# Last front unit of shared work laid between the last attention batches, attention normalised tile by tile, two batches of result rows on PE

## The chip, the cores and the metric

One core of one Trainium2 chip runs the whole program. The metric is the device time of one execution in microseconds (us); lower is better.

## The reference

The input x has 8 batches of 512 tokens of width 128. It is normalised over its width (xn). Two branches read xn and are added to x:

```python
q, k, v = mlp(xn, "q"), mlp(xn, "k"), mlp(xn, "v")      # gelu(xn W1 + b1) W2 + b2
scores = einsum('bid,bjd->bij', q, k) / scale * tril     # no softmax
attn = layernorm(scores @ v) * ln_w + ln_b
shared = geglu(xn @ Ws1 + bs1) @ Ws2 + bs2               # 512 hidden columns, halved by geglu
routed = sum over the top 2 of 12 experts of w_e * (geglu(xn @ We1[e] + be1[e]) @ We2[e] + be2[e])
out = x + attn + shared + routed
```

## The kernel before

The engines' programs are written out by hand: every engine has its own ordered list of instructions, and they meet only at semaphores. The 4096 tokens are 32 tiles of 128 (four to a batch, TPB = 4). There are these stages.

**Front (0 to 64 us).** x is loaded and normalised, transposed into xT_hi and xT_lo (a number split in two parts, so that three products of the fast kind make one exact enough), q, k and v are made, and the routing is computed. GpSimd (POOL) pushes each token's row twice into slot_x with 64 indirect DMAs (line 370), sorted by expert. SyncE (SP) waits for all of them (line 318) before it loads rows of slots (`load_rows`, line 308).

**Shared work, front part (64 to 85 us).** A unit is the shared branch of one batch. `shared_up(b, c)` on PE makes a gate half and a value half, three matmuls each (lines 939 to 941, 128x512), for c = 0, 1; `shared_gate` on ACT (line 489) takes the gelu; `shared_product` on DVE (line 725) multiplies; `shared_down(b)` on PE (line 1067, 8 small products, 16 instructions) makes the result and `add_shared(b)` on DVE (line 745) adds it to x_all. AHEAD = 5 units (batches 0 to 4) run here, units 5 to 7 at the end of the kernel.

**Attention (82 to 118 us).** The causal product has no softmax, so it is linear: each batch has `diag` (L1076, own-tile scores), `keys` (L1083, transposed keys), `states` (L1090, sums of key times value), and `attend` (L1099 and L1101). DVE masks the scores (`scores_diag`, L752) and sums the states (`states_out`, L761 to L765); ACT copies (`keys_out` L496, `attention_out` L500, which writes o_all over qT_all). The loop over b issues states(b), diag and keys of b + 2, and attend(b). attend(b) waits for states_out(b). DVE also takes statistics of each finished batch (`attention_stats`, L770) and, for batches 0 to 3 in the pass b = 5, `attention_moments(0)` (L590 to L598). In the pass b = 6 ACT and DVE split the first expert tile's weights (`weight_high` L521, `weight_low` L858), in the pass b = 7 PE transposes its rows (`slot_transposes`, L1121), ACT and DVE split them (`rows_high` L525, `rows_low` L863).

**Experts (118 to 286 us).** 43 expert tiles of 256 slots each. In tile j PE issues, for c = 0, 1, 2: `expert_up(j, c)` (six matmuls of 128x256, L939 to L941, into one of the four banks UP_BANKS), after c = 0 the transposes of tile j + 1, and `expert_down(j - 1, c)` (L1148, four instructions). expert_up(j, 0) waits for e_lo, that is for weight_low(j) and rows_low(j) of DVE:

```python
                if c == 0:
                    pe.wait_ge(e_lo, 2 * j + 2)
```

ACT has weight_high(j + 1), gelu of c = 0 (`expert_gate`, L532), rows_high(j + 1), `weigh_rows(j - 2)` (L538), two more gelus. DVE has expert_rows(j - 2) (L877, adds the bias; waits for expert_down), weight_low(j + 1), `expert_act(j, 0)` (L869), rows_low(j + 1), two more expert_act. POOL writes the weighed rows to `result` by two indirect DMAs for a tile (`scatter_rows`, L376).

The attention's layernorm is laid into these tiles by tables that are keyed by j. At the end of the tiles 2, 5, 8, 11, 14, 17, 20 and 23 ACT normalises one batch, four instructions of 128x128 in a row (`attention_normal`, L506). One tile later DVE runs `add_attention` (L784, times ln_w, then L787, into x_all), two tiles later `add_bias` (L740). Both stand behind expert_act(j, 2). SHIFT_AT and MOMENTS_AT say in which tiles the small statistics are made; POOL takes the root (`c_root_of`, L383, 2.9 us).

**End (286 to 312.6 us).** PE makes the shared units 5 to 7. SP waits until the last scatters have landed (L328), loads the results of all batches in the order LOADS (L330, 512 KB each) and stores the sums in the order STORES (L336, 256 KB each). For the batches in SUMS = (0, 2, 4) PE sums x_all and two result rows by products with the identity (`sum_first` L1187, `sum_rows` L1193), ACT copies the sum back (`sum_out`, L570); for the other five DVE adds (`add_experts`, L920). SUMMED holds the count of DVE's adds to x_all after which a batch may be stored.

## Time and profile before

| | |
|---|---|
| median of 3 runs | 311.82 us (311.73 to 313.17) |
| the profiled execution, own time | 314.37 us |
| its span | 312.6 us |
| mean granted clock of TensorE | 0.989 |
| PE busy | 297.0 us (95%) |
| PE weight load busy | 271.3 us (87%) |
| DVE busy | 233.8 us (75%) |
| ACT busy | 202.1 us (65%) |
| POOL busy | 164.4 us (53%) |
| bytes moved by DMA | 59.85 MB, 191 GB/s over the span |

The span is that of the one profiled execution, from its first to its last instruction; its own time has 1.77 us around it. Matmuls overlap each other by about two fifths, so a PE that is counted busy is not idle, but it need not be at its peak. L numbers are lines of the kernel before.

### The profile page before, as it was taken

The numbers are of one execution on the slowest core, as the hardware profiler recorded it, in microseconds if no ns is written. First come the engines' busy times: TensorE is split into PE (matmuls) and PEld (weight loads), VectorE is DVE, ScalarE is ACT, GpSimd is POOL, SyncE is SP. The second block draws the span as 40 slices with busy tenths as digits, with TensorE's granted clock in tenths as the row PEclk, the third lists the DMA queues.
The fourth block names the chain that finished last, engine by engine and source line by source line (L and its number), as shares of the span: only waits on it lengthen the run. The fifth ranks groups of instructions, "written<-read, shape, count | busy, mean of one in ns | idle before, by whom it ended". The sixth has DMA issues, their size and how long they took to land.

```text
span 312.6 us, 6976 instructions
## 1 busy us (share of the span) xinstructions
PE 297.0 (95%) x2229; PEld 271.3 (87%) x2229; DVE 233.8 (75%) x675; ACT 202.1 (65%) x450; POOL 164.4 (53%) x170
## 2 busy tenths in 40 slices
PE   8899899999999879999999999999999999999994
PEld 8677677689999879999989989989999999998861
DVE  4998975786456655897797797887977777774582
ACT  3687688542223316978888888789788887785402
POOL 3658877777777230285455454544654445556100
PEclk9999999999999969999999999999999999999999
DMA  7914643113569320377876866866787877741598
GB/s 210 299 58 127 188 160 120 52 63 102 159 187 362 94 68 2 118 220 235 251 229 208 266 199 212 266 200 224 250 269 253 270 259 243 238 119 54 175 389 260
DMA packets 40532, 59.85 MB, mean 191 GB/s; under 512 B 5360, under 2 KB 24432, under 8 KB 40272
## 3 DMA queue, kind: packets, MB, share of 16 engines
q1 hardware_dynamic: 35696, 49.44, 51.5%
q0 software_dynamic: 4800, 9.97, 8.9%
q8 instruction: 17, 0.28, 0.3%
q14 instruction: 19, 0.16, 0.2%
HBM read 45.24 MB, written 15.17 MB: 193 GB/s over the span
## 4 chain that ended last, share of the span: by engine, by line
PE 62%; DVE 21%; ACT 8%; issue 5%; DMA 1%; POOL 1%; SPq 0%; DVEq 0%
PE bank L1148 10%; PE bank L939 9%; PE bank L940 8%; PE bank L941 8%; DVE xT_lo L858 5%; PE bank L1067 5%; DVE wide L869 4%; ACT qT_all L506 3%; PE bank L1099 3%; PE bank L1076 2%; PE bank L1005 2%; ACT xT_hi L521 2%; PE bank L1101 2%; DVE xT_lo L863 2%; PE bank L1121 2%
## 5 line engine op out<-in xcount | busy, mean ns | idle before, releaser
L376 POOL DMA_INDIRECT result<-h_sb,wide x86 | 84.3, 980 | 91.0 <-ACT h_sb L538 76.8
L939 PE MATMUL bank<-xT_hi 128*128 128x256 f32 x258 | 83.7, 324 | 4.4 <-DVE xT_lo L863 3.9
L1148 PE MATMUL bank<-down,wide 128*128 128x128 f32 x516 | 78.3, 275 | 0.2 <-DVE wide L869 0.2
L532 ACT ACTIVATE gate_sb<-bank,down 128x256 f32<-128x256 f32 x129 | 59.8, 471 | 23.8 <-PE bank L941 23.0
L370 POOL DMA_INDIRECT slot_x<-wide,slot x64 | 62.9, 983 | 22.1 <-issue 18.1
L869 DVE SCALAR_TENSOR_TENSOR wide<-bank,down,gate_sb 128x256 f32<-128x256 f32 x129 | 60.2, 478 | 17.9 <-ACT gate_sb L532 16.0
L941 PE MATMUL bank<-xT_hi,xT_lo 128*128 128x256 f32 x258 | 72.9, 282 | 0.0
L940 PE MATMUL bank<-xT_lo,xT_hi 128*128 128x256 f32 x258 | 72.8, 282 | 0.0
L1148 PEld LDWEIGHTS bank<-down,wide 128*128 128x128 f32 x516 | 68.1, 191 | 0.4 <-DVE wide L869 0.4
L939 PEld LDWEIGHTS bank<-xT_hi 128*128 128x128 f32 x258 | 49.3, 191 | 7.7 <-DVE xT_lo L863 7.7
L858 DVE TENSOR_TENSOR xT_lo<-up,xT_hi 128x768 fp32r<-128x768 f32 x43 | 41.0, 953 | 14.2 <-ACT xT_hi L521 14.2
L940 PEld LDWEIGHTS bank<-xT_lo,xT_hi 128*128 128x128 f32 x258 | 49.2, 191 | 0.0
L941 PEld LDWEIGHTS bank<-xT_hi,xT_lo 128*128 128x128 f32 x258 | 48.7, 189 | 0.0
L521 ACT ACTIVATE xT_hi<-up 128x768 fp32r<-128x768 f32 x43 | 36.0, 838 | 0.0
L538 ACT ACTIVATE h_sb<-h_sb,wide 128x128 f32<-128x128 f32 x86 | 29.8, 397 | 7.5 <-DVE h_sb L877 7.5
L489 ACT ACTIVATE gate_sb<-bank,bcol 128x512 f32<-128x512 f32 x16 | 11.0, 688 | 17.5 <-PE bank L941 17.5
L435 ACT ACTIVATE h_sb<-bank,bcol 128x512 f32<-128x512 f32 x24 | 16.3, 688 | 9.3 <-PE bank L1005 8.9
L877 DVE TENSOR_TENSOR h_sb<-bank,down 128x256 f32<-128x256 f32 x43 | 17.8, 415 | 1.1 <-PE bank L1148 1.1
L725 DVE SCALAR_TENSOR_TENSOR shared_act<-bank,bcol,gate_sb 128x512 f32<-128x512 f32 x16 | 11.8, 750 | 8.6 <-ACT gate_sb L489 8.5
L863 DVE TENSOR_TENSOR xT_lo<-bank,xT_hi 128x256 fp32r<-128x256 f32 x43 | 17.8, 413 | 0.0
L525 ACT ACTIVATE xT_hi<-bank 128x256 fp32r<-128x256 f32 x43 | 16.2, 376 | 1.1 <-PE bank L1121 1.1
L1121 PE MATMUL bank<-cst,wide 128*128 128x128 f32 x86 | 16.6, 275 | 0.0
(127 smaller groups left out, 498.8 us busy)
## 6 DMA issues: line engine op xcount, KB each, us to landing
up<-in_expert SPq DMA_DIRECT2D x43, 384.0 KB, 3.4
down<-in_expert SPq DMA_DIRECT2D x43, 259.0 KB, 3.6
wide<-slot_x SPq DMA_DIRECT2D x43, 132.0 KB
wide<-result SPq DMA_DIRECT2D x8, 512.0 KB, 6.9
out<-x_all SPq DMA_DIRECT2D x8, 256.0 KB, 2.9
slot_x<-in_pads SPq DMA_DIRECT2D x12, 132.0 KB
x_all<-in_x SPq DMA_DIRECT2D x3, 512.0 KB, 6.2
wide<-wide SPq DMA_DIRECT2D x3, 512.0 KB, 3.8
```

The costliest lines, as they stand in the source:

```text
L370: nc.gpsimd.indirect_dma_start(slot_x, bass.IndirectOffsetOnAxis(ap=slot[:, k, t:t + 1], axis=0), wide[k][:, t, :], None).then_inc(pushed[ ...
L376: nc.gpsimd.indirect_dma_start(result, bass.IndirectOffsetOnAxis(ap=xs_sb[j % ROW_RING][:, s, D:D + 1].bitcast(u32), axis=0), ys_sb[:, j % ...
L521: nc.scalar.activation(e1_hi[j % 2], e1_sb[k][:, :], ACT.Copy).then_inc(e_whi, 1)
L532: nc.scalar.activation(egate[:, m % 4, :], bank[UP_BANKS[m % 4]][:, 0:SLOTS], ACT.Gelu, bias=e2_sb[j % WEIGHT_RING][:, CR + c:CR + c + 1]) ...
L538: last = nc.scalar.activation(ys_sb[:, j % RESULT_RING, n, :], ys_sb[:, j % RESULT_RING, n, :], ACT.Copy, scale=xs_sb[j % ROW_RING][:, n, ...
L858: nc.vector.tensor_tensor(e1_lo[j % 2], e1_sb[j % WEIGHT_RING][:, :], e1_hi[j % 2].bitcast(fp32), ALU.subtract).then_inc(e_lo, 1)
L863: nc.vector.tensor_tensor(xsT_lo[j % 2], bank[2][:, 0:SLOTS], xsT_hi[j % 2].bitcast(fp32), ALU.subtract).then_inc(e_lo, 1)
L869: nc.vector.scalar_tensor_tensor(eact[:, j % 2, c, :], bank[UP_BANKS[m % 4]][:, SLOTS:2 * SLOTS], e2_sb[j % WEIGHT_RING][:, c:c + 1], egat ...
L939: mm(dst, w_high, x_high, start=True, stop=False)
L940: mm(dst, w_high, x_low, start=False, stop=False)
L941: return mm(dst, w_low, x_high, start=False, stop=True)
L1148: last = mm(bank[u][:, s * D:(s + 1) * D], eact[:, u, c, s * P:(s + 1) * P], e2_sb[j % WEIGHT_RING][:, W_DOWN + c * D:W_DOWN + (c + 1) * D ...
```

## The change

PE, ACT and DVE get a new order in four places. (1) Unit 4 leaves the front part: shared_up(4, 0) stands between states(6) and attend(6), shared_up(4, 1) and the first transposes between states(7) and attend(7), and shared_down(4) behind attend(7). Its banks change (`shared_banks`, `down_bank`), and the waits of the first expert_up on c_out fall away. attention_moments(0) moves from the attention to expert tile 0, attention_stats(6) behind rows_low(0), weight_high(0) one pass earlier. (2) ACT normalises one tile in each of the expert tiles 3 to 34, between expert_gate(j, 1) and expert_gate(j, 2); add_attention comes every fourth tile (7, 11, ... 35), add_bias two tiles later. (3) DVE issues expert_rows(j - 1) behind expert_act(j, 1) in place of expert_rows(j - 2) ahead of the tile; ACT issues weigh_rows(40) ahead of the last tile's first gelu. (4) At the end PE sums the batches 0 and 4, DVE the other six; loads, stores and counts are reordered.

```diff
 STATS_AT = {1: 7}
-MOMENTS_AT = {2: 1}
-SHIFT_AT = {1: 0, 5: 1}
-NORMAL_AT = {2: 0, 5: 1, 8: 2, 11: 3, 14: 4, 17: 5, 20: 6, 23: 7}
-ADD_AT = {j + 1: b for j, b in NORMAL_AT.items()}
-BIAS_AT = {j + 2: b for j, b in NORMAL_AT.items()}
+MOMENTS_AT = {0: 0, 3: 1}
+SHIFT_AT = {2: 0, 8: 1}
+NORMAL_FROM = 3
+ADD_AT = {NORMAL_FROM + (b + 1) * TPB: b for b in range(BATCH)}
+BIAS_AT = {j + 2: b for j, b in ADD_AT.items()}
 EARLIER = AHEAD + 2 * BATCH
-SUMMED = {1: EARLIER + 4, 3: EARLIER + 7, 5: EARLIER + 9, 6: EARLIER + 11, 7: EARLIER + 13}
-SUMS = (0, 2, 4)
+SUMMED = {1: EARLIER + 3, 2: EARLIER + 6, 3: EARLIER + 9, 5: EARLIER + 11, 6: EARLIER + 13, 7: EARLIER + 15}
+SUMS = (0, 4)
 SUM_BANK = 4
-LOADS = (1, 0, 3, 2, 5, 4, 6, 7)
-STORES = (1, 3, 0, 5, 2, 6, 4, 7)
+LOADS = (1, 2, 0, 3, 4, 5, 6, 7)
+STORES = (1, 2, 0, 3, 5, 4, 6, 7)
 C_ID = 0
...
     return GROUPS[g][0] + GROUPS[g][1]
+def shared_banks(b, c):
+    if b < AHEAD - 1:
+        return bank[4 + c], bank[c]
+    if b == AHEAD - 1:
+        return bank[4 + 2 * c], bank[5 + 2 * c]
+    return bank[4 + c], bank[6 + c]
+def down_bank(b):
+    if b < AHEAD - 1:
+        return bank[2 + b % 2]
+    return bank[3 - max(0, b - AHEAD) % 2]
 def over_tiles(ap):
...
             act.wait_ge(d_act, n - CS + 1)
-        nc.scalar.activation(gate_sb[:, c, :], bank[4 + c][:, :], ACT.Gelu,
+        nc.scalar.activation(gate_sb[:, c, :], shared_banks(b, c)[0][:, :], ACT.Gelu,
                              bias=bcol[:, B_S1 + CS + c:B_S1 + CS + c + 1]).then_inc(d_gate, 1)
...
         nc.scalar.activation(batch(o_all, b), bank[at][:, :].rearrange("p (t d) -> p t d", d=D), ACT.Copy).then_inc(c_out, 1)
-    def attention_normal(b):
-        n = [b in s for s in SETS].index(True)
+    def attention_normal(t):
+        n = [t // TPB in s for s in SETS].index(True)
         act.wait_ge(c_shift, n + 1)
-        for t in range(b * TPB, (b + 1) * TPB):
-            last = nc.scalar.activation(o_all[:, t, :], o_all[:, t, :], ACT.Identity, bias=shift[:, t:t + 1],
-                                        scale=rstd[:, t:t + 1])
-        last.then_inc(c_on, 1)
-    for b in range(AHEAD):
+        nc.scalar.activation(o_all[:, t, :], o_all[:, t, :], ACT.Identity, bias=shift[:, t:t + 1],
+                             scale=rstd[:, t:t + 1]).then_inc(c_on, 1)
+    for b in range(AHEAD - 1):
         for c in range(CS):
...
             keys_out(b + 2, PAIRS[(b + 2) % 3][1])
-        if b == BATCH - 2:
-            act.wait_ge(d_a, CS * AHEAD)
+        if b == BATCH - 3:
+            act.wait_ge(d_a, CS * (AHEAD - 1))
             weight_high(0)
-        if b == BATCH - 1:
+        elif b == BATCH - 2:
+            shared_gate(AHEAD - 1, 0)
+        elif b == BATCH - 1:
+            shared_gate(AHEAD - 1, 1)
             rows_high(0)
...
             weight_high(j + 1)
+        if j + 1 == EXPERT_TILES:
+            weigh_rows(j - 2)
         expert_gate(j, 0)
...
             rows_high(j + 1)
-        if j >= 2:
-            weigh_rows(j - 2)
-        if j + 1 == EXPERT_TILES:
+            if j >= 2:
+                weigh_rows(j - 2)
+        else:
             weigh_rows(j - 1)
         expert_gate(j, 1)
+        if 0 <= j - NORMAL_FROM < TILES:
+            attention_normal(j - NORMAL_FROM)
         expert_gate(j, 2)
-        if j in NORMAL_AT:
-            attention_normal(NORMAL_AT[j])
     weigh_rows(EXPERT_TILES - 1)
...
         n = CS * b + c
-        at = c if b < AHEAD else 6 + c
         dve.wait_ge(d_a, n + 1)
...
             dve.wait_ge(d_y, b - 1)
-        nc.vector.scalar_tensor_tensor(shared_act[:, b % 2, c, :], bank[at][:, :], bcol[:, B_S1 + c:B_S1 + c + 1],
+        nc.vector.scalar_tensor_tensor(shared_act[:, b % 2, c, :], shared_banks(b, c)[1][:, :], bcol[:, B_S1 + c:B_S1 + c + 1],
                                        gate_sb[:, c, :], ALU.add, ALU.mult).then_inc(d_act, 1)
...
         added(b, nc.vector.tensor_tensor(batch(x_all, b), batch(x_all, b),
-                                         bank[2 + b % 2][:, :].rearrange("p (t d) -> p t d", d=D), ALU.add))
+                                         down_bank(b)[:, :].rearrange("p (t d) -> p t d", d=D), ALU.add))
     def scores_diag(b, at):
...
     def add_attention(b):
-        dve.wait_ge(c_on, b + 1)
+        dve.wait_ge(c_on, TPB * (b + 1))
         nc.vector.tensor_tensor(batch(o_all, b), batch(o_all, b), over_tiles(brow[:, R_LNW:R_LNW + D]), ALU.mult).then_inc(c_w, 1)
...
     dve.wait_ge(a_xn_act, BATCH)
-    for b in range(AHEAD):
+    for b in range(AHEAD - 1):
         shared_product(b, 0)
...
     scores_diag(0, 6)
-    add_shared(AHEAD - 1)
+    add_shared(AHEAD - 2)
     scores_diag(1, 0)
...
         states_out(b, PAIRS[b % 3][0])
-        if b:
+        if 0 < b < BATCH - 1:
             attention_stats(b - 1)
...
             scores_diag(b + 2, PAIRS[(b + 2) % 3][0])
-        if b == 5:
-            attention_moments(0)
-        if b == BATCH - 2:
+        elif b == BATCH - 2:
             weight_low(0)
+            shared_product(AHEAD - 1, 0)
+        else:
+            shared_product(AHEAD - 1, 1)
     rows_low(0)
+    attention_stats(BATCH - 2)
     for j in range(EXPERT_TILES):
-        if j >= 2:
-            expert_rows(j - 2)
         if j + 1 < EXPERT_TILES:
...
             rows_low(j + 1)
-        if j + 1 == EXPERT_TILES:
+        else:
             expert_rows(j - 1)
         expert_act(j, 1)
+        if 0 < j < EXPERT_TILES - 1:
+            expert_rows(j - 1)
         expert_act(j, 2)
+        if j == 0:
+            add_shared(AHEAD - 1)
         if j in STATS_AT:
...
     for b in range(AHEAD, BATCH):
-        if b == BATCH - 1:
+        if b >= AHEAD + 2:
             add_shared(b - 2)
...
         shared_product(b, 1)
+    add_experts(1)
     add_shared(BATCH - 2)
-    add_experts(1)
+    add_experts(2)
     add_shared(BATCH - 1)
-    add_experts(3)
-    for b in range(AHEAD, BATCH):
+    for b in (3, 5, 6, 7):
         add_experts(b)
...
         n = CS * b + c
-        to = c if b < AHEAD else 6 + c
+        gate, to = shared_banks(b, c)
         at = slice(b * SEQ, (b + 1) * SEQ)
-        if b:
+        if b and b != AHEAD - 1:
             pe.wait_ge(d_gate, n - CS + 1)
         cols = slice(HS + c * P, HS + (c + 1) * P)
-        split_mm(bank[4 + c][:, :], ws1_hi[:, cols], ws1_lo[:, cols], xT_hi[:, at], xT_lo[:, at]).then_inc(d_g, 1)
-        if b:
+        split_mm(gate[:, :], ws1_hi[:, cols], ws1_lo[:, cols], xT_hi[:, at], xT_lo[:, at]).then_inc(d_g, 1)
+        if b == AHEAD - 1:
+            pe.wait_ge(c_out, BATCH - 2 + c)
+        elif b:
             pe.wait_ge(d_act, n - CS + 1)
         cols = slice(c * P, (c + 1) * P)
-        split_mm(bank[to][:, :], ws1_hi[:, cols], ws1_lo[:, cols], xT_hi[:, at], xT_lo[:, at]).then_inc(d_a, 1)
+        split_mm(to[:, :], ws1_hi[:, cols], ws1_lo[:, cols], xT_hi[:, at], xT_lo[:, at]).then_inc(d_a, 1)
     def shared_down(b):
...
             pe.wait_ge(b_v, BATCH)
-        elif b < AHEAD:
+        elif b < AHEAD - 1:
             pe.wait_ge(x_add, b - 1)
-        elif b == BATCH - 1:
-            pe.wait_ge(x_add, EARLIER + 1)
+        elif b < AHEAD + 1:
+            pe.wait_ge(x_add, b)
+        elif b > AHEAD + 1:
+            pe.wait_ge(x_add, EARLIER + b - AHEAD - 1)
         for t in range(TPB):
             for c in range(CS):
-                last = mm(bank[2 + b % 2][:, t * D:(t + 1) * D], shared_act[:, b % 2, c, t * P:(t + 1) * P], ws2_sb[:, c, :],
+                last = mm(down_bank(b)[:, t * D:(t + 1) * D], shared_act[:, b % 2, c, t * P:(t + 1) * P], ws2_sb[:, c, :],
                           start=(c == 0), stop=(c == CS - 1))
...
     pe.wait_ge(a_hi, BATCH)
-    for b in range(AHEAD):
+    for b in range(AHEAD - 1):
         for c in range(CS):
...
     keys(0, 7)
-    shared_down(AHEAD - 1)
+    shared_down(AHEAD - 2)
     diag(1, 0)
...
             pe.wait_ge(e_lo, 2 * j + 2)
-        if m == 1:
-            pe.wait_ge(c_out, 6)
-        elif m == 3:
-            pe.wait_ge(c_out, 7)
         if m >= 4:
...
             keys(b + 2, PAIRS[(b + 2) % 3][1])
-        if b == BATCH - 1:
-            pe.wait_ge(x_add, AHEAD)
+        elif b == BATCH - 2:
+            shared_up(AHEAD - 1, 0)
+        else:
+            shared_up(AHEAD - 1, 1)
+            pe.wait_ge(x_add, AHEAD - 1)
             slot_transposes(0)
         attend(b, PAIRS[b % 3][1])
+    shared_down(AHEAD - 1)
     for j in range(EXPERT_TILES - 1):
```

## Rows read from the trace of the kernel before

**Rows 1.** Windows of five stretches; busy us (instructions), PEclk, DMA share, GB/s

```profile
110.40:113.90 3.50, 3.46 (x22) 3.45 (x22) 1.62 (x5) 0.60 (x1) 2.16 (x1) 0.70 0.42 115
...
113.90:118.00 4.10, 3.49 (x17) 3.10 (x15) 1.98 (x8) 0.38 (x1) 0.00 (x0) 0.50 0.00 0
...
121.40:226.00 104.60, 100.74 (x835) 97.69 (x836) 89.26 (x194) 87.19 (x213) 51.92 (x51) 1.00 0.69 214
...
293.00:306.00 13.00, 13.00 (x67) 9.30 (x66) 9.26 (x15) 1.98 (x3) 0.00 (x0) 1.00 1.02 360
...
306.00:312.00 6.00, 2.00 (x5) 0.57 (x3) 0.94 (x2) 1.19 (x2) 0.00 (x0) 1.00 0.93 270
```

**Rows 2.** Timeline of PE, shared units 3 and 4; start, duration, engine, line, operation

```profile
73.16 0.48 PE L939 MATMUL bank<-xT_hi,ws_hi 128*128 128x512 f32 x1
...
75.98 1.95 PE L1067 MATMUL bank<-ws_sb,shared_act 128*128 128x128 f32 x16
...
77.68 0.48 PE L939 MATMUL bank<-xT_hi,ws_hi 128*128 128x512 f32 x1
```

**Rows 3.** Timeline of PE, last attention batches and first expert tiles; idle before in brackets

```profile
107.71 0.83 PE L1090 MATMUL bank<-v_all,s_all 128*128 128x128 f32 x6
...
110.44 0.71 PE L1099 MATMUL bank<-v_all,s_all 128*128 128x128 f32 x4 [1.90 <-DVE s_all L765]
...
114.90 1.22 PE L1099 MATMUL bank<-v_all,s_all 128*128 128x128 f32 x4 [0.61 <-DVE s_all L765]
...
117.91 0.56 PE L939 MATMUL bank<-xT_hi 128*128 128x256 f32 x1
...
121.39 0.39 PE L939 MATMUL bank<-xT_hi 128*128 128x256 f32 x1 [0.55 <-DVE xT_lo L863]
```

**Rows 4.** Timeline of SP's queue, first loads of slot rows

```profile
106.12 5.83 SPq L308 DMA_DIRECT2D wide<-slot_x  x6
```

**Rows 5.** DMA issues; count, KB each, us from issue to landing

```profile
up<-in_expert SPq DMA_DIRECT2D x43, 384.0 KB, 3.4
...
cst<-in_first SPq DMA_DIRECT2D x1, 70.0 KB, 2.5
```

**Rows 6.** Timeline of PE, starts of expert_up(j, 0) thirteen tiles apart, without attention work

```profile
233.05 0.36 PE L939 MATMUL bank<-xT_hi 128*128 128x256 f32 x1
...
281.13 0.36 PE L939 MATMUL bank<-xT_hi 128*128 128x256 f32 x1
```

**Rows 7.** Timelines of ACT and DVE in such a tile

```profile
232.89 0.47 ACT L532 ACTIVATE gate_sb<-bank,down 128x256 f32<-128x256 f32 x1 [0.68 <-PE bank L941]
...
231.71 0.41 DVE L863 TENSOR_TENSOR xT_lo<-bank,xT_hi 128x256 fp32r<-128x256 f32 x1
...
233.40 0.48 DVE L869 SCALAR_TENSOR_TENSOR wide<-bank,down,gate_sb 128x256 f32<-128x256 f32 x1 [0.67 <-ACT gate_sb L532]
```

**Rows 8.** Timelines of DVE, PE and ACT in a tile with add_attention, and attention_normal

```profile
182.22 0.68 DVE L784 TENSOR_TENSOR qT_all<-qT_all,brow 128x512 f32<-128x512 f32 x1
...
183.54 0.42 DVE L877 TENSOR_TENSOR h_sb<-bank,down 128x256 f32<-128x256 f32 x1
...
185.60 0.39 PE L939 MATMUL bank<-xT_hi 128*128 128x256 f32 x1
...
189.53 1.64 ACT L506 ACTIVATE qT_all<-qT_all,shift,rstd 128x128 f32<-128x128 f32 x4
```

**Rows 9.** Timeline of DVE, attention_moments(0) and what follows it

```profile
108.59 0.18 DVE L590 TENSOR_TENSOR mean<-stats 128x16 f32<-128x16 f32 x1
...
109.45 0.28 DVE L761 COPY s_all<-bank 128x128 f32<-128x128 f32 x1
```

**Rows 10.** Timelines of ACT and POOL, rows of the last expert tile

```profile
287.21 0.70 ACT L538 ACTIVATE h_sb<-h_sb,wide 128x128 f32<-128x128 f32 x2 [1.83 <-DVE h_sb L877]
...
288.56 0.96 POOL L376 DMA_INDIRECT result<-h_sb,wide  x1 [0.30 <-issue]
```

**Rows 11.** Timeline of PE, result rows of three batches at the end

```profile
302.69 5.31 PE L1193 MATMUL bank<-wide,cst 128*128 128x512 f32 x12
```

## Prediction

> **What bounds the kernel now.** I read four views, in this order. The windows by stage first: PE is busy nearly all the time, so only its idle time, its clock and its order can give anything. Two stretches stand out. In the last attention batches the granted clock is 0.70 and then 0.50, the lower of its two levels (1.2 GHz), and in the expert tiles up to 226 us PE has 3.9 us of idle time [rows 1]. The timeline of PE then shows what leads to it: attend(6) waits 1.90 us for DVE's states_out, the clock falls soon after, and attend(7) waits 0.61 us [rows 3]. The timelines of one expert tile show a plain tile at (281.13 - 233.05) / 13 = 3.70 us with nobody late [rows 6], against tiles where weight_low, behind add_attention or behind four attention_normal, comes late. Last the windows of the end: from 293 to 312 us the DMA engines are full, 360 GB/s x 13 us + 270 x 6 = 6.3 MB [rows 1], exactly the 8 loads of 0.524 MB and 8 stores of 0.262 MB. That stage is bound by bytes.
>
> **The change, part by part.**
>
> **1. Front part loses a unit.** One unit takes 77.68 - 73.16 = 4.52 us, 2.82 of it shared_up and 1.70 shared_down [rows 2]. POOL and SP do not follow: the pushes and the row loads keep their times. Everything on PE up to states(6) comes 4.52 us earlier: 107.71 becomes 103.19. **-4.52 us.**
>
> **2. The end of the attention.** Before, states(6) to the first expert_up took 117.91 - 107.71 = 10.20 us [rows 3]. 1.90 + 0.61 = 2.51 are waits. The slow clock cost 3.50 x 0.30 = 1.05 and 3.49 x 0.50 = 1.75 [rows 1], 2.80 together. The bare work is 4.89 us. After, unit 4 is added: 4.89 + 4.52 = 9.41. Is it free of waits? states(6) 103.19 to 103.87, gate half to 104.55, value half to 105.23 (its wait for attention_out(5), out at 104.0, is over). DVE meanwhile has no moments, 0.86 us [rows 9], between the mask and states_out, which ends at 105.0. So attend(6) runs 105.23 to 106.9, states(7) to 107.6, shared_up(4, 1) to 108.9 (attention_out(6) is out at 107.5); DVE has stats(5), weight_low(0) and a product before states_out(7), done at 108.6. Then the first transposes, attend(7) to 110.8 and shared_down(4) to 112.6. With no gap I take the clock to stay at its upper level (2.4 GHz) as everywhere else; if a gap of the size of 1.90 us remains, it falls. Row loads: the first is issued at 106.12 [rows 4]; a 70 KB load landed after 2.5 us, 384 KB ones after 3.4 [rows 5]; this one has 132 KB and is nearest to the first, so 108.6 to 109.5, and PE asks at 108.9. The cost lies between 0 and 0.6; I take 0. expert_up(0, 0) starts at 103.19 + 9.4 = 112.6 in place of 117.91 less 4.52 = 113.4: **-0.8 us.** The waits on c_out and the moved banks cost nothing: what they wait for ended over 1 us before.
>
> **3. First expert tile.** expert_up(1, 0) followed (0, 0) by 121.39 - 117.91 = 3.48 us, 0.55 of it a wait, because weight_high(1) stood behind attention_out(7) and DVE had everything after it [rows 3]. The bare work is three expert_up and two transposes. An expert_down is 0.45 of the 3.70, so 3.70 - 3 x 0.45 = 2.35. Now attention_out(7) ends at 111.4, a full shared_down earlier than the first tile: weight_high(1) 112.1, weight_low(1) 113.0, rows_low(1) 114.6, and PE comes at 112.6 + 2.35 = 114.9. **-1.1 us.**
>
> **4. Expert tiles.** From expert_up(1, 0) to expert_up(42, 0) are 41 tiles, 151.6 us of bare work. Before it took 281.13 - 121.39 = 159.7 [rows 3, 6]: 8.1 us of stalls, about 1.0 for each of 8 groups.
> ACT: a plain tile leaves 0.68 us idle before the third gelu [rows 7]. One normal step is 0.485 long and 0.385 in a run of four ((1.64 - 0.485) / 3) [rows 8]. It fits: 0, and the four in a row that made weight_high late are gone.
> DVE: add_attention is still one lump, 183.54 - 182.22 = 1.32 us. Its old chain to the next PE start was 185.60 - 182.22 = 3.38, with expert_rows (0.42, 0.34 as a step) in it [rows 8]; that moves ahead of expert_act(j, 2), so 3.04. In a plain tile PE starts at 233.05 and expert_act(j, 2) at 233.40; behind expert_rows, which waits for expert_down's end near 233.30, it ends at 234.05, 1.00 after PE's start [rows 6, 7]. 1.00 + 3.04 = 4.04 against 3.70: **0.34 us of stall in each of 8 tiles, 2.7 us.** Ends: 0, and 1.0 as now. add_bias (some 0.62) is hidden, since rows_low ends at 232.12, 0.93 ahead of PE [rows 6, 7]. In tile 0 add_shared(4) (0.6) and the moments (0.86) precede 3.04 - 1.32 = 1.72 of weight_low to rows_low: from 116.0 to 119.2, PE due at 118.6: 0.55. The other early statistics fit in the 0.93; the root on POOL is asked for two tiles later. Stalls after: 3.25. **-4.9 us.** Weights and rows arrive as in the plain stage, which already ran at 3.70.
>
> **5. Last tile.** POOL's last two scatters start at 288.56 with only their 0.30 of issue before them, while ACT had the rows at 287.21 + 0.70 = 287.91 [rows 10]: POOL had a queue, which began with weigh_rows(40), late behind a gelu. With that ahead of the gelu POOL starts 0.6 earlier and catches up. **-0.55 us** (0 to -0.65).
>
> **6. The end.** PE loses one batch of sums, 5.31 / 3 = 1.8 us of rows and half that of x_all [rows 11], 2.6 us; DVE gets two more adds of 0.7 and starts add_experts(1) 1.5 us earlier. But the same 6.3 MB pass through full DMA engines [rows 1]. **0**, with ends -2.1 (the last store issued that much earlier counts in full) and +0.6 (a store that comes late leaves a hole).
>
> Sum: 4.52 + 0.8 + 1.1 + 4.9 + 0.55 = 11.9 us. The profiled execution has a span of 312.6 and a time of 314.37, 2.55 above the median of 311.82; the same difference is taken from both: span 300.7, **median 299.9 us.**
>
> **Rivals.**
> A. DVE keeps the stalls. add_attention may lose 1.0 in each group as before, if DVE has not recovered from add_bias and the statistics. For it: DVE works 2.7 of 3.70 us in a plain tile, and 4.0 in one with the lump. Against: the tile after it is empty. 8 x (1.0 - 0.34) = 5.3 less gain: 305.1. Chance 0.10.
> B. A single step costs more than one in a run. By rows 0.485 - 0.385 = 0.10 us for each of 32, 3.2 us if ACT bounds: 303.1. For it speaks that ACT's tile has little idle time; against, that this 0.68 stands where the step is put. The Trainium skill, "VectorE: DVE Perf Modes", section "The TRN2 errata — SBUF-src ops pay a fixed extra latency per instruction", says that ScalarE too pays a fixed latency for each instruction that reads SBUF, and that many small tiles pay it each; its 224 + 128 cycles at 1.2 GHz would be 0.29 us, an estimate from that page, and the row's 0.485 decides. Chance 0.07.
> C. Rows land late. PE waits 0.6 us or a little more for the first transposes, and the clock may fall once more as it did after 1.90 us of gap: 0.6 plus up to 2.8 [rows 1, 3]: 300.5 to 303.3. Chance 0.08.
> D. Better than forecast: add_attention is absorbed (2.7), or the end gives 2.1. 297.2 to 297.8. For the end speaks that the last store waits for PE's last sum at 308.0 [rows 11]; against, the full engines. Chance 0.10.
> E. Slower than before: ACT becomes the bound. If attention_normal, in front of expert_gate(j, 2), delays that gelu by its full 0.485, and with it expert_act(j, 2) and weight_high(j + 2), 32 tiles lose 15.5 us on top of DVE's stalls, more than all that is gained: 311.8 - 11.9 + 15.5 = 315.4. It decides from 11.9 / 32 = 0.37 us of delay a tile, that is once ACT's idle 0.68 has shrunk to about 0.1 [rows 7, 8]. Chance 0.02.
> F. The change does not do what it says, unit 4 still runs after the attention's waits or a table is never met. The tables name tiles 3 to 37 and all are reached; chance 0.01, about 308.
>
> **How the numbers follow.** The forecast has the remaining 0.62: 299.9, its own range 298.5 to 302. The range 297.2 to 303.8 takes in B, C and D and leaves A, E, F and some tails, under 2 in 10. A measurement of this kernel can tell about 0.5% (1.6 us) from no change. Faster by more: all but E and part of A and F, 0.96; same 0.02; slower 0.02.
>
> **What would show it.** PE without idle brackets and with clock 1.00 from states(6) on; expert_up(0, 0) near 112.6; no wait of PE in tiles with a normal step, one of 0.3 us every fourth tile; expert_up(42, 0) near 269.7; POOL's last scatter begins 0.1 us after ACT's rows; the span from the first result load to the end 20.5 us as now. A wait of PE for slot rows, a clock below 1, or waits of 1.0 us in the expert tiles would prove it wrong.

## The result and the profile after

The changed kernel took **304.21 us** (median of 4 executions, 302.41 to 305.35), the one before 312.04 beside it on the same chip: ratio **0.9737** (0.9682 to 0.9793). It is faster, by less than forecast: 299.9 was predicted, 303.8 was the upper end of the range.

The profiled execution is the quickest of the four. Its time is 302.41 and its span 300.6, and 1.8 us lie between time and span in all executions below. The sum had come to a span of 300.7. The page of the changed kernel (header, the engines' busy times, and of the 40 slices PE, PEclk and DMA):

```profile
span 300.6 us, 6966 instructions
...
PE 288.5 (96%) x2223; PEld 266.3 (89%) x2223; DVE 235.8 (78%) x677; ACT 204.0 (68%) x449; POOL 168.7 (56%) x170
...
PE   8899899999999999999999999999999999999991
...
PEclk9999999999999999999999999999999999999998
DMA  7915644112559630588877778776778777731599
```

PE is still the bound. Its clock is full up to the last slice, where it has nothing more to do (its mean over the span is thus 0.996 even without a fall); before, it fell in the attention [rows 1]. The windows of the same kernel, by stage (busy us of each engine, PEclk, DMA share, GB/s):

```profile
102.00:113.00 11.00, 11.00 (x88) 10.44 (x87) 7.52 (x21) 5.07 (x9) 1.56 (x2) 1.00 0.32 86
...
126.00:222.00 96.00, 95.21 (x813) 94.07 (x812) 83.50 (x177) 85.70 (x202) 55.96 (x53) 1.00 0.78 246
...
281.00:294.00 13.00, 13.00 (x73) 9.62 (x71) 10.27 (x16) 2.09 (x4) 0.00 (x0) 1.00 0.98 346
294.00:300.60 6.60, 0.32 (x1) 0.00 (x0) 1.62 (x3) 0.60 (x1) 0.00 (x0) 0.83 0.92 271
```

The first line answers to the two attention windows of [rows 1]: PE busy for 11.00 of 11 us at full clock, where it had been at 0.70 and 0.50. In the expert tiles PE shows 0.8 us idle in 96, in place of 3.9 in 104.6. The end has the same full DMA engines. The timeline of PE from the last attention batches on answers to [rows 3]:

```profile
103.00 0.83 PE L1114 MATMUL bank<-v_all,s_all 128*128 128x128 f32 x6
...
106.62 0.83 PE L1114 MATMUL bank<-v_all,s_all 128*128 128x128 f32 x6
...
108.67 0.38 PE L1145 MATMUL bank<-cst,wide 128*128 128x128 f32 x2
108.89 0.61 PE L1123 MATMUL bank<-v_all,s_all 128*128 128x128 f32 x4
...
110.45 1.95 PE L1091 MATMUL bank<-ws_sb,shared_act 128*128 128x128 f32 x16
112.16 0.36 PE L959 MATMUL bank<-xT_hi 128*128 128x256 f32 x1
...
114.60 0.38 PE L959 MATMUL bank<-xT_hi 128*128 128x256 f32 x1
...
118.91 0.39 PE L959 MATMUL bank<-xT_hi 128*128 128x256 f32 x1 [0.35 <-DVE xT_lo L879]
```

states(6) at 103.00, the first transposes at 108.67 with no bracket, so the rows were there, shared_down(4) at 110.45, expert_up(0, 0) at 112.16. The waits of 1.90, 0.61 and 0.55 are gone. The one wait that is left is that of expert_up(2, 0), for what DVE has to do in its tile 0; from expert_up(1, 0) to there it is 118.91 - 114.60 = 4.31 us. The first line of PE in tile 42 starts at 270.02.

Then a tile with add_attention, in the timelines of DVE and PE, with the normal step of ACT in the tile before. This answers to [rows 8]:

```profile
142.14 0.68 DVE L800 TENSOR_TENSOR qT_all<-qT_all,brow 128x512 f32<-128x512 f32 x1
142.85 0.69 DVE L803 TENSOR_TENSOR x_all<-x_all,qT_all 128x512 f32<-128x512 f32 x1
143.46 0.95 DVE L874 TENSOR_TENSOR xT_lo<-up,xT_hi 128x768 fp32r<-128x768 f32 x1
...
144.73 0.41 DVE L879 TENSOR_TENSOR xT_lo<-bank,xT_hi 128x256 fp32r<-128x256 f32 x1
```

```profile
141.12 0.36 PE L959 MATMUL bank<-xT_hi 128*128 128x256 f32 x1
...
145.20 0.39 PE L959 MATMUL bank<-xT_hi 128*128 128x256 f32 x1
```

```profile
140.18 0.48 ACT L519 ACTIVATE qT_all<-qT_all,shift,rstd 128x128 f32<-128x128 f32 x1
140.96 0.47 ACT L544 ACTIVATE gate_sb<-bank,down 128x256 f32<-128x256 f32 x1 [0.30 <-PE bank L961]
```

ACT still has 0.30 us to spare behind the normal step, so that step is hidden. DVE's lump pushes rows_low to 144.73, and the next tile starts at 145.20, 4.08 after the last. All eight such tiles are 4.07 to 4.08 us long, the others from expert_up(2, 0) on 3.69 to 3.73. That is 0.37 us of stall each, where about 1.0 was lost before.

At the end, from the timelines of ACT and POOL (against [rows 10]) and of SP's queue:

```profile
276.10 0.70 ACT L550 ACTIVATE h_sb<-h_sb,wide 128x128 f32<-128x128 f32 x2 [1.84 <-DVE h_sb L893]
```

```profile
277.07 0.96 POOL L390 DMA_INDIRECT result<-h_sb,wide  x1 [0.59 <-ACT h_sb L550]
```

```profile
280.64 4.21 SPq L344 DMA_DIRECT2D wide<-result  x8
287.85 0.38 SPq L350 DMA_DIRECT2D out<-x_all  x1
```

POOL starts 277.07 - 276.80 = 0.27 us after ACT's rows and now waits for them, 0.65 before. First result load to end: 300.6 - 280.64 = 19.96 us, 20.5 before.

### The profile page after: what moved, and what is told of

Its sections match the earlier page's. It is cut to its first block, busy times and chain, and to the rows that moved or that the text cites. A ratio compares the mean times of both kernels' runs of the same rounds, so it can differ in the third digit from the quotient of the medians.

```text
span 300.6 us, 6966 instructions
## 1 busy us (share of the span) xinstructions
PE 288.5 (96%) x2223; PEld 266.3 (89%) x2223; DVE 235.8 (78%) x677; ACT 204.0 (68%) x449; POOL 168.7 (56%) x170
## 4 chain that ended last, share of the span: by engine, by line
PE 70%; DVE 19%; issue 5%; ACT 2%; POOL 1%; DMA 1%; DVEq 0%
PE bank L1168 15%; PE bank L959 11%; PE bank L960 10%; PE bank L961 10%; PE bank L1091 4%; DVE wide L885 3%; PE bank L1123 3%; PE bank L1145 2%; PE bank L1100 2%; PE bank L1025 2%; DVE x_all L803 2%; PE bank L1114 2%; PE bank L1125 2%; DVE x_all L940 2%; DVE qT_all L800 2%
## 5 line engine op out<-in xcount | busy, mean ns | idle before, releaser
L390 POOL DMA_INDIRECT result<-h_sb,wide x86 | 87.2, 1014 | 67.6 <-ACT h_sb L550 53.4
L544 ACT ACTIVATE gate_sb<-bank,down 128x256 f32<-128x256 f32 x129 | 61.0, 474 | 22.2 <-PE bank L961 21.5
L885 DVE SCALAR_TENSOR_TENSOR wide<-bank,down,gate_sb 128x256 f32<-128x256 f32 x129 | 61.7, 479 | 6.7 <-ACT gate_sb L544 4.9
```

The costliest lines, as they stand in the source:

```text
L390: nc.gpsimd.indirect_dma_start(result, bass.IndirectOffsetOnAxis(ap=xs_sb[j % ROW_RING][:, s, D:D + 1].bitcast(u32), axis=0), ys_sb[:, j % ...
L544: nc.scalar.activation(egate[:, m % 4, :], bank[UP_BANKS[m % 4]][:, 0:SLOTS], ACT.Gelu, bias=e2_sb[j % WEIGHT_RING][:, CR + c:CR + c + 1]) ...
L885: nc.vector.scalar_tensor_tensor(eact[:, j % 2, c, :], bank[UP_BANKS[m % 4]][:, SLOTS:2 * SLOTS], e2_sb[j % WEIGHT_RING][:, c:c + 1], egat ...
```

## The experiments

Every ratio is against the kernel before on the same chip. "Spans" are those of single executions of one kernel, with the granted clock as a mean over the span. Apart from products of zeros that are added or removed, all of these kernels do the whole work.

**1. The changed kernel and the kernel before, once more** (no edit). Was the distance between 300.6 and the median chance, and what do both kernels do in many executions?

> The changed kernel once more. Theory S (the steps of the prediction hold, and what separates its executions, 302.4 to 305.4 us, is TensorE's clock outside the changed stages): the span follows the granted clock, about span x (1 - clock): 300.6 at 0.996, 302 to 303.5 at 0.985 to 0.989, and a profile of a longer execution shows its stretch of 0.5 clock in the front part (0 to 64 us), with the expert tiles as long as in the first profile (up(1, 0) to up(42, 0) 154.8 us). Rival T (the expert tiles themselves vary, by DMA landings or POOL): the clock in the front is 1.00, and the tiles take 2 to 3 us longer in the longer executions. Median 303 to 305 by both.

> The kernel before, once more, for its clock. Theory R (the profiled execution of before was not typical: its fall to 0.50 in the last attention batches, 2.8 us, is absent from most executions, while the waits of 1.90 and 0.61 us are always there): most executions have a clock of 0.99 to 1.00 and a span of 310.3 to 311.8, those at 1.00 some 2.3 us under 312.6, and a profile taken at such a clock shows the two waits with clock 1.00 behind them. Rival Q (the fall at the attention is in every execution and other executions of the changed kernel are simply longer): the profile shows 0.50 between 112 and 118 us again, and the executions at a clock of 0.99 to 1.00 have it too.

The changed kernel took 303.23 us (302.81 to 304.32), ratio 0.9691 (0.9668 to 0.9714), with spans of 301.0 and 301.3 at clock 0.997 and 0.996, and 301.4, 302.3 and 302.5 at 0.993 to 0.987. The profile is one of the last kind (302.5, 0.987). Its tiles are as long as those above, but everything stands some 1.4 us later. Windows of its front:

```profile
10.00:12.00 2.00, 1.72 (x13) 1.66 (x13) 1.93 (x10) 1.08 (x3) 1.27 (x1) 0.83 1.11 332
12.00:14.00 2.00, 2.00 (x7) 1.61 (x6) 1.86 (x20) 1.57 (x4) 1.51 (x1) 0.50 1.21 289
14.00:16.00 2.00, 2.00 (x12) 1.74 (x12) 1.90 (x7) 0.98 (x2) 1.36 (x2) 0.82 0.89 260
```

and ahead of them, in the timelines of PE, the first transposes of x of this execution and of the one without a fall:

```profile
8.57 0.63 PE L977 MATMUL bank<-cst,wide 128*128 128x128 f32 x4 [1.08 <-ACT wide L429]
```

```profile
8.30 0.63 PE L977 MATMUL bank<-cst,wide 128*128 128x128 f32 x4 [0.66 <-ACT wide L429]
```

The clock falls to 0.50, its lower level of 1.2 GHz, for 2 us and is 0.82 around it, in front code that the change doesn't touch. The kernel before took 313.27 us (311.74 to 316.32) over 12 executions, ratio to itself 1.0009 (0.998 to 1.0038). Its profile (span 314.5, clock 0.984) has three falls. Windows:

```profile
12.00:14.00 2.00, 2.00 (x7) 1.68 (x6) 1.86 (x20) 1.24 (x4) 1.27 (x1) 0.50 1.21 292
...
38.00:40.00 2.00, 2.00 (x5) 0.98 (x6) 1.90 (x9) 0.29 (x1) 1.72 (x2) 0.56 1.18 404
...
114.00:116.00 2.00, 2.00 (x11) 2.00 (x11) 0.81 (x1) 0.00 (x0) 1.34 (x1) 0.50 0.31 85
```

The third is the one the prediction had read as a fixed cost. Counted over the batches of experiments 1, 5, 6 and 7 the kernel before ran 68 times: 16 at clock 1.000 with spans of 309.9 to 310.7, 15 at 0.995 and 17 at 0.991 or 0.992 (some 310.8 to 312.2), the others down to 0.984 (315.0); median 311.5. Both profiles of this kernel have the fall in the attention, and a quarter of its executions have none at all: what it costs is an affair of the single execution.

**2. Four steps of attention_normal in a row**, at the end of the tile before add_attention. How much is the one-by-one order worth, and does a single step cost more (rival B)?

```diff
-                if 0 <= j - NORMAL_FROM < TILES:
-                    attention_normal(j - NORMAL_FROM)
                 expert_gate(j, 2)
+                if j + 1 in ADD_AT:
+                    for t in range(ADD_AT[j + 1] * TPB, (ADD_AT[j + 1] + 1) * TPB):
+                        attention_normal(t)
```

> Only the single steps undone: ACT normalises the four tiles of a batch in a row at the end of tile j = 6, 10, ... 34, all else as changed. Theory S: the lump of 1.54 us makes weight_high(j + 2) late, on which weight_low and, behind add_attention, PE hang. Before, a group with both lumps lost 1.0 us, now one loses 0.34: 3 to 6 us longer than e1_again. Rival B (single steps cost more than four in a row): equal or up to 3 us shorter. Rival A2 (only the distance of four tiles instead of three between groups matters, not the single steps): within 1 us of e1_again.

309.17 us (308.02 to 311.06), ratio 0.9889 (0.9857 to 0.9921). From the groups by line, PE's weight loads in this kernel:

```profile
L960 PEld LDWEIGHTS bank<-xT_hi 128*128 128x128 f32 x258 | 49.0, 190 | 7.8 <-DVE xT_lo L880 7.8
```

and in the changed one:

```profile
L959 PEld LDWEIGHTS bank<-xT_hi 128*128 128x128 f32 x258 | 49.2, 191 | 3.1 <-DVE xT_lo L879 3.1
```

Each group is now two tiles of 4.36 and 4.07 us in place of one of 4.07, so 8 x 0.65 = 5.2 us; the medians differ by 5.9. The single steps are worth that much, though each is 0.48 long against a mean of (1.64 / 4) = 0.41 in a row: the 32 short instructions cost nothing, since ACT had room where they stand. Rival B is out. The Trainium skill, "VectorE: DVE Perf Modes", section "The TRN2 errata — SBUF-src ops pay a fixed extra latency per instruction", says that a ScalarE instruction that reads SBUF pays a fixed extra time, whatever its size. The trace agrees that a good part is fixed: weight_high, with six times the columns (128x768), takes 0.83 us in the changed kernel.

**3. Unit 4 back in the front**, all else as changed. What do terms 1 to 3 bring together?

```diff
-            for b in range(AHEAD - 1):
+            for b in range(AHEAD):
                 for c in range(CS):
                     shared_up(b, c)
...
-                elif b == BATCH - 2:
-                    shared_up(AHEAD - 1, 0)
-                else:
-                    shared_up(AHEAD - 1, 1)
-                    pe.wait_ge(x_add, AHEAD - 1)
+                if b == BATCH - 1:
+                    pe.wait_ge(x_add, AHEAD)
                     slot_transposes(0)
                 attend(b, PAIRS[b % 3][1])
-            shared_down(AHEAD - 1)
...
```

These are PE's lines; the banks and the orders of ACT and DVE follow them.

> Only the move of unit 4 undone: it runs in the front part with its old banks, the attention's end has no filler; moments, statistics and the single steps stay as changed. Theory S: 4.5 us come back from the unit, the gap before attend(6) is 1.0 instead of 1.9 us (no moments), the clock may or may not fall: 5 us longer without a fall, 7 to 8 with one. Rival U (the unit only filled time that was free anyway, the gain came from the moved moments): 0 to 2 us longer.

305.9 us (305.6 to 307.71), ratio 0.9791 (0.9763 to 0.982). The waits are back, in the timeline of PE:

```profile
109.77 0.71 PE L1109 MATMUL bank<-v_all,s_all 128*128 128x128 f32 x4 [1.03 <-DVE s_all L774]
113.30 0.71 PE L1109 MATMUL bank<-v_all,s_all 128*128 128x128 f32 x4 [0.82 <-DVE s_all L774]
118.27 0.39 PE L947 MATMUL bank<-xT_hi 128*128 128x256 f32 x1 [0.78 <-DVE xT_lo L872]
```

1.03 + 0.82 + 0.78 = 2.63 us, and the tile behind is 3.72 long in place of 4.31, since add_shared(4) isn't in it. The kernel is 2.7 us longer than the changed one in experiment 1, not the 5 I had expected: that sum counted the unit's 4.5 us as won, but the unit is only moved, and what it brings is the gaps it fills. The clock doesn't fall in the attention of this profile: the first gap is 1.03 and not 1.90, since attention_moments(0) stays out of DVE's way. So the moved moments alone may be enough against that fall, which experiment 8 tries.

**4. The end as before**: three batches of sums on PE, the old orders of loads, stores and of DVE.

```diff
-SUMS = (0, 4)
+SUMS = (0, 2, 4)
-LOADS = (1, 2, 0, 3, 4, 5, 6, 7)
-STORES = (1, 2, 0, 3, 5, 4, 6, 7)
+LOADS = (1, 0, 3, 2, 5, 4, 6, 7)
+STORES = (1, 3, 0, 5, 2, 6, 4, 7)
...
```

> Only the end undone: three batches summed on PE, loads, stores and DVE's adds in the old order. Theory S (the end is bound by the 6.3 MB): within 0.6 us of e1_again; PE's last sum 2.6 us later, the span from the first result load to the end 20.3 to 21 us in both. Rival D (the last store waits for PE's sum): 1.5 to 2.6 us longer.

304.54 us (303.51 to 306.29), ratio 0.9728 (0.9696 to 0.976). Its three quickest executions (clock 0.998 to 1.000) have spans of 301.7 to 301.9. The changed kernel's eight quickest, in experiments 1, 6 and 7 and the first batch, have 300.6 to 301.4, the middle one 301.1: the new end brings some 0.7 us. The profiles agree, with 20.69 us from first load to end in place of 19.96. That is a little over what I had expected of a stage bound by bytes (0.6) and far from rival D (1.5 to 2.6). PE's last product ends 299.94 - 283.81 = 16.13 us after the first load here and 294.32 - 280.64 = 13.68 in the changed kernel, so 2.4 us of PE's time bring 0.7: bytes bound this stage, nearly.

**5. add_attention split**: its product in tile j, its addition one tile later. Is the DVE lump what is left of the stalls?

```diff
                 if j in ADD_AT:
-                    add_attention(ADD_AT[j])
+                    weigh_attention(ADD_AT[j])
+                if j - 1 in ADD_AT:
+                    add_attention(ADD_AT[j - 1])
...
```

> add_attention cut in two: the multiplication in tiles 7, 11, ... and the addition one tile later. Theory S (the 0.37 us that every fourth expert tile takes over 3.70 is DVE's lump of 1.32 us): all those tiles take 3.70, 8 x 0.37 = 3.0 us shorter than the changed kernel, expert_up(1, 0) to expert_up(42, 0) 152.3 us in place of 155.3 with the 0.6 of the first tile. Rival (the tile is late for ACT's single steps or for add_bias): the 4.07 tiles stay, or move, less than 1 us.

**299.79 us** (299.34 to 301.61), ratio 0.9579 (0.9549 to 0.961). The group of PE's weight loads again:

```profile
L963 PEld LDWEIGHTS bank<-xT_hi 128*128 128x128 f32 x258 | 49.1, 190 | 0.6 <-DVE xT_lo L881 0.5
```

All tiles from expert_up(2, 0) on are 3.69 to 3.73 us. The three quickest spans are 297.5 to 297.8, 3.4 less than the 301.1 above. Eight lumps at 0.37 make 3.0, and the tiles alone sum to 3.2.

**6. Fewer and more products of zeros ahead of the kernel's work** (WARM is 80 in both kernels; they keep PE busy until x is there). Is the fall at 10 to 16 us caused by the wait before the first transposes?

> WARM = 96 in place of 80, 16 more products of zeros ahead of the first transposes, about 0.9 us of them. Theory W (the clock falls near 11 us where PE sat idle for 1.08 us between the last product of zeros and the first transposes, which come when x has landed): with the gap closed no execution falls there, clocks 0.995 to 1.00 in all, median 1 to 1.5 us under the changed kernel, 301.5 to 302.5, and a smaller spread. Rival (the fall comes from the thin work after the transposes, 12 to 18 us): clocks of 0.985 to 0.99 in some executions as before, median the same.

> WARM = 40: PE's products of zeros end some 2.3 us sooner, so the idle time ahead of the first transposes is near 3 us. Theory W (that idle time makes the clock fall at 10 to 16 us): all executions fall, median 1 to 2 us over the control, clocks at or under 0.99. Rival W2 (the thin work of 8 to 18 us decides, and chance): the same mix of clocks as the control, median within 0.7 us.

> WARM = 144: 64 more products of zeros, some 3.6 us, so PE has no idle time ahead of the first transposes and starts them 2 to 3 us late. Theory W: no fall at 10 to 16 us in any execution (clock 0.996 or more), the late start costs up to 2 us of front, spread under 1 us. Rival W2: the fall still comes in some executions, with clocks of 0.985 to 0.99.

> The changed kernel a third time, as the control of e9 and e10 on the same chip. Both theories: span 300.6 to 301.3 with clock 0.996 or more in about half of the executions, 1.3 to 3 us more at 0.985 to 0.993 in the others; median 302.5 to 304.5.

With 40: 308.35 us (304.82 to 309.45), clocks of 0.967 to 0.989; ratio 0.9774 (0.9712 to 0.9837). The wait is 3.48 us, and the windows show what follows:

```profile
9.00:20.00 11.00, 11.00 (x42) 8.88 (x41) 7.25 (x38) 5.36 (x12) 4.15 (x3) 0.50 0.70 189
...
40.00:50.00 10.00, 9.61 (x43) 6.92 (x43) 6.75 (x37) 5.19 (x11) 7.60 (x7) 0.83 0.66 225
```

PE is busy for all of these 11 us and at half clock; the second fall is behind a wait of 0.71 at 40.31. With 96, on another chip: 303.82 us (302.59 to 305.08), ratio 0.9694 (0.9659 to 0.9728); three spans of 300.8 to 301.2 and three of 302.8 to 303.3, so no gain. I had expected no fall; its profile has a wait of 0.54 left and falls behind it. With 144: 306.64 us (306.21 to 307.44), ratio 0.9767 (0.9721 to 0.9812); in its profile no fall at 10 to 16 us, but one at 38 to 43 behind a wait of 0.73, and the transposes start up to 3 us later. Its clocks of 0.988 to 0.994 miss the 0.996 that I had expected. The changed kernel itself beside them (control): 305.23 us (302.92 to 306.51), ratio 0.971 (0.9656 to 0.9763), spans of 301.1 to 304.7. A longer wait makes the fall longer, and a late start costs more than it saves.

Side by side, the 18 profiles of this case say more of the first place. In nine of them PE waited 0.54 to 3.48 us before the first transposes, and eight of these have the clock at 0.50 from 12 to 14 us (the ninth is the first profile of the changed kernel, with 0.66). In the other nine it waited 0.42 us or less, and none fell there. The work behind the wait was no thinner where it fell: from 10 to 12 us PE is busy for 1.72 of 2 us in the profile of experiment 1, which falls, and in the first one of the changed kernel, which doesn't. The length of the wait goes with the time that the 80 products of zeros took, 5.90 to 7.40 us. At the second place, near 36 us, the wait is 0.69 to 0.75 in all 16 profiles where it isn't filled, and the clock fell behind it in six: there its length doesn't decide.

**7. All three waits of the front filled**: 104 products of zeros at the start, 4 ahead of the second transposes and 12 ahead of hidden(9), near 36 us.

```diff
-WARM = 80
+WARM = 104
...
+                if m == 9:
+                    fill(to[:, 0:P], 12)
...
             logits(0)
+            fill(bank[5][:, 0:P], 4)
             transposes(1)
```

> The changed kernel with products of zeros where PE waits in the front part: WARM = 104, 4 products ahead of the second transposes, 12 ahead of hidden(9), which waits 0.7 us near 36 us. Theory W (the waits let the clock fall): no execution under 0.993, spans within 1 us of each other, 300.6 to 302 (the filling may cost up to 0.7). Rival W2 (chance, or the thin work of 10 to 16 us): falls at 0.984 to 0.990 in half of the executions as in the control.

> The changed kernel, control of e13 on the same chip. Both theories: spans of 300.6 to 301.3 at a clock of 0.993 or more in a third to a half of the executions, 302 to 304.7 in the others.

303.38 us (303.05 to 303.62), ratio 0.9697 (0.9666 to 0.9729), and all six spans lie within 0.5 us: 301.3 to 301.8, clocks of 0.993 to 0.998. The unfilled kernel beside it (control): 303.34 (302.7 to 305.25), ratio 0.9701 (0.9663 to 0.9739), spans of 300.9 to 303.5, clocks of 0.985 to 0.996. Windows of the filled kernel:

```profile
10.00:16.00 6.00, 5.72 (x44) 4.85 (x42) 5.72 (x30) 4.29 (x9) 4.16 (x3) 1.00 1.05 292
...
36.00:42.00 6.00, 5.85 (x30) 3.87 (x29) 4.77 (x14) 4.00 (x9) 5.18 (x5) 1.00 1.10 348
```

The filled kernel's profile has no fall, and its other five spans leave no room for one like those of the control: the 2.6 us between executions are gone. The filling itself costs some 0.5 us over the best spans, so the medians are equal.

**8. The kernel before with attention_moments(0) moved to tile 0**, nothing else.

```diff
-MOMENTS_AT = {2: 1}
+MOMENTS_AT = {0: 0, 2: 1}
...
-                if b == 5:
-                    attention_moments(0)
```

> The kernel before with one thing changed: attention_moments(0) moved from between the mask and states_out(6) to the end of expert tile 0. Theory R: the wait ahead of attend(6) falls from 1.90 to 1.03 us and the executions that had a fall of the clock there lose it, while the front's falls stay: median 1 to 2.5 us under before, spans of 309.3 to 310.8 the most. Rival (the moments only filled a wait, or tile 0 gets as much later as the gap is shorter): within 0.5 us of before.

311.55 us (311.16 to 314.08) over 12 executions, 313.77 for the kernel before beside it: ratio 0.994 (0.9903 to 0.9976). The waits before attend(6), attend(7) and expert_up(1, 0) are 1.03, 0.82 and 0.78, and the windows of its profile have the clock at 1.00 there:

```profile
110.00:112.00 2.00, 1.41 (x12) 1.41 (x13) 1.97 (x7) 0.25 (x1) 0.00 (x0) 1.00 0.43 111
112.00:114.00 2.00, 1.31 (x12) 1.07 (x11) 0.98 (x5) 0.98 (x2) 0.00 (x0) 1.00 0.47 123
114.00:116.00 2.00, 1.88 (x16) 1.88 (x17) 1.17 (x6) 0.01 (x1) 0.00 (x0) 1.00 0.15 49
```

Eight of 12 spans are 309.4 to 309.8, and six of 12 executions have clock 1.000, against three of 17 of the kernel before beside it. One moved call of 0.86 us thus seems enough against the fall in the attention; a single profile shows that place.

**9. The best version**: the split of experiment 5, WARM = 96, and add_shared(4) in tile 5 in place of tile 0; then with the fillings.

```diff
-                if j == 0:
+                if j == 5:
                     add_shared(AHEAD - 1)
```

> Both together, and add_shared(4) moved from expert tile 0 to tile 5. Theory S with W: 3.0 for the split, 0.6 for the first tile, 1 to 1.5 for the clock: 4.6 to 5.1 us under the changed kernel, 298 to 299. Without W 299.5 to 300.

> e8_best once more (split add_attention, add_shared(4) in tile 5, WARM = 96): span 297.1 at the full clock. Under W, with the wait near 36 us unfilled, falls in some executions: 298.5 to 299.5 of span in them; the five of e8 without any were partly luck. Under W2 the same.

> e8_best with the filling of e13. Theory W: all executions within 1 us, median 298.9 to 299.6. Rival W2: median 299 to 301.5 with spans up to 3 us apart.

**298.91 us** (298.86 to 299.64), ratio 0.955 (0.9522 to 0.9577), and on another chip 298.97 (298.8 to 299.49), ratio 0.9559 (0.9528 to 0.959). Every tile from expert_up(1, 0) on is 3.69 to 3.72 us long; spans are 297.0 to 297.8 at clocks of 0.994 to 0.998 in all 11 executions. For the repeat, with the wait near 36 us unfilled, I had expected falls in some of the six; none has one by its clock. With the fillings 299.73 (298.95 to 300.5), ratio 0.9585 (0.9552 to 0.9617). That is a miss: I had expected all six within 1 us, and they are 1.5 apart, three of them at clocks of 0.992 and 0.993 with spans of 298.2 to 298.7. The fillings save nothing here. Without them the best version is 4.3 to 4.4 us below the changed kernel's 303.23 and 303.34.

## Why the prediction was wrong

**The step that failed is the last line of the sum**: "the same difference is taken from both". The span of the profiled execution came out at 300.7 forecast, 300.6 measured. The median came out 4.3 us above the forecast, in two parts.

- *A term that only the profiled execution has.* The 2.80 us of slow clock in step 2 were read from an execution with a fall in the attention, span 312.6. The median of 311.82 stands for a span of 310.0, and the 16 executions at clock 1.000 have 309.9 to 310.7, the middle one 310.2: they had no fall to lose. (The fall itself cost 312.6 - 310.2 = 2.4 us.) The 2.55 us between profile and median were stated and then not asked about. From executions without a fall to executions without a fall the change brings 310.2 - 301.1 = 9.1 us, 2.8 less than the 11.9 of the sum. From 311.82 that gives 302.7.
- *Which executions were drawn.* Both kernels also fall in the front, in code that the change doesn't touch. Of 21 executions of the changed kernel 8 had a clock of 0.993 or more and spans of 300.6 to 301.4, and 13 had 0.984 to 0.990 and 301.9 to 304.7; their median is 302.3. The 68 of the kernel before have 311.5. So the falls cost the one 1.2 us and the other 1.3 at the median, and the change brings 9.2 us with them too. The 311.82 came from three executions whose median had no fall, while the four of the changed kernel had three falls: that is the other 1.5 us (304.2 - 302.7), and by these counts it is chance. Of the three later medians of the changed kernel two, 303.23 and 303.34, lie within the stated range, and 305.23 doesn't. In the profiles with falls the clock falls at 10 to 16 us, at 37 to 42, or at both. Experiments 6 and 7 speak for the waits of PE there as a condition: lengthened, the fall grows; filled, the profile has none.

The terms of the sum, in the profiled execution of the changed kernel:

| step | forecast | measured | from |
|---|---|---|---|
| 1 unit leaves the front | -4.52 | -4.71 | 107.71 to 103.00 |
| 2 end of attention | -0.8 | -1.04 | 10.20 to 112.16 - 103.00 |
| 3 first tile | -1.1 | -1.04 | 3.48 to 114.60 - 112.16 |
| 4 expert tiles | -4.9 | -4.3 | 159.7 to 270.02 - 114.60 |
| 5, 6 last tile and end | -0.55 | -0.9 | 31.5 to 300.6 - 270.02 |
| together | -11.9 | -12.0 | 312.6 to 300.6 |

That the span was met to 0.1 us is luck in part: step 4 fell short by 0.6 and the others made it up, and 300.6 is the shortest of the 21 spans. Step 4 was the worst sized: behind DVE's tile 0 PE lost 0.61 and not 0.55, each of eight lumps 0.37 and not 0.34, and the tiles in between run at 3.70 to 3.73. Step 5 gave 0.4 of its 0.55. Step 6 was put at 0, and experiment 4 shows some 0.7. Step 2 had the mechanism right (no gap, clock at its upper level, rows in time), but its 2.80 us were no property of the kernel.

**The rivals.** A would have had eight tiles of 4.7 us; they are 4.08. B and E needed ACT late; PE's weight loads wait 3.1 us in all, for DVE. C's fall of the clock didn't come where it was put, since the rows were there at 108.67; a fall of that kind came in the front, which no rival named. D is a third there, 0.7 of 2.1 at the end, and the 2.7 of a fully absorbed add_attention took the edit of experiment 5. F: the timeline shows unit 4 where the change puts it.

**What stays open.** Why one execution falls and another doesn't behind the same wait near 36 us. In the profile without falls PE waits 0.70 us at 35.87; in that of the control in experiment 6, 0.74 at 36.32 and the clock falls. Nor is it shown why the best version, with the same front code but for 16 more products, never had a clock under 0.994 in 11 executions, while the changed kernel with those 16 alone fell in three of six. For the first place the profiles answer: in both of the best version no wait is left before the first transposes, and in that of WARM = 96 alone there was one of 0.54. For the second they don't: the best version still waits 0.69 and 0.71 us there. Its filled form, with no such wait, had spans 1.5 us apart. Nor does the mean clock account for every long span: 299.8 at 0.994 in experiment 5, 303.3 at 0.994 with WARM = 96, 307.7 at 0.989 with WARM = 40; each run left one profile, and none is of these executions. The Trainium skill, "TensorE: Matmul & The Clock Gate", section "Part 1: The HAM clock gate (the "warmup" mystery)", says that the unit which judges PE's activity runs free of the kernel's start, so that one kernel shows different numbers of slow matmuls from run to run. That fits 80 products of zeros that take 5.90 us in one trace and 7.40 in another, but no run here could test it.

## What to carry to other kernels

Before a difference worked out on one profiled execution is taken from a median, put that execution's clock beside those of the timed ones: a term made of slow clock belongs to executions, not to the kernel, and may not be subtracted from a median that never had it. A median of three or four may have drawn falls or none: here that alone was 1.5 us. A unit of work that is moved brings only the gaps that it fills, and the gap that lets the clock fall may be closed by a smaller move (here one call of 0.86 us). Small steps cost nothing while they stand in front of an engine's idle time, and what is left of a stall is then the largest lump on the next engine: halve that one too.

## What the runs showed of the hardware

- Waits of PE of 0.54 to 1.52 us in the front were followed by a granted clock of 0.50 for about 2 us, and less than full around it, in some executions and not in others of one kernel; the changed kernel's executions with a low clock were 0.8 to 3.6 us over the 301.1 of those without. Behind a wait of 3.48 us the clock was 0.50 for 11 us in which PE was never idle.
- In the attention, waits of 1.03 and 0.82 us left the clock at 1.00 (the profiles of experiments 3 and 8). A wait of 1.90 was followed by 0.50 in both profiles of the kernel before, while 16 of its 68 executions had a mean clock of 1.000.
- 144 products of zeros at the start put the first transposes at 11.0 us, where those of 80 had them at 8.0 to 8.8: PE ran all of them first.
